# x loads moved to two hardware queues, and both halves of a weight load on one semaphore

**Profile.** One profiled execution on the slowest core, in us unless ns is written; L12 is line 12 of the kernel. 1 busy time (PEld: TensorE's weight loads), 2 busy tenths in 40 slices (PEclk: granted clock), 3 DMA queues, 4 the chain that ended last, 5 costly groups with the idle time before them and its releaser, 6 DMA issues.

```text
span 1684.3 us, 25908 instructions; the slowest of 8 cores (1660.6 to 1684.3 us)
## 1 busy us (share of the span) xinstructions
PE 1109.7 (66%) x9240; PEld 870.6 (52%) x9240; DVE 602.2 (36%) x861; ACT 356.5 (21%) x1185; POOL 80.6 (5%) x96
## 2 busy tenths in 40 slices
PE   0111369788988988879431221699999999999700
PEld 0100157566776766667310110477777777777600
DVE  2576663455445555542635444100000000000580
ACT  2112212112222222112232323222222222222200
POOL 2000000000000000000000000000000000000141
PEclk9999999899999999999755555699999999999955
DMA  9913325667776676771543353123422422422399
GB/s 229 303 50 100 51 81 134 162 170 175 176 180 173 154 178 165 169 164 60 138 163 125 127 149 150 51 51 63 89 51 54 98 51 51 93 59 51 105 296 347
DMA packets 39997, 220.41 MB, mean 131 GB/s; under 512 B 4850, under 2 KB 4866, under 8 KB 21442
## 3 DMA queue, kind: packets, MB, share of 16 engines
q0 software_dynamic: 11792, 84.46, 25.4%
q1 hardware_dynamic: 23330, 100.74, 18.5%
q10 hardware_dynamic: 4752, 33.56, 5.4%
HBM read 252.86 MB, written 33.55 MB: 170 GB/s over the span
## 4 chain that ended last, share of the span: by engine, by line
PE 38%; DVE 27%; DMA 20%; issue 8%; ACT 3%; DVEq 1%; ACTq 0%; POOLq 0%; POOL 0%; SPq 0%
PE pm L382 31%; DMA mring<-mw 16%; DVE wmb L352 7%; DVE psj_i L307 6%; PE pt L216 5%; DVE sums_h L259 2%; ACT junk L532 2%; DMA mo<-x 2%; PE pm L396 2%; DVE xbst L274 1%; DMA y<-wmb 1%; DVE mo L546 1%; DVEq L688 1%; DVE cmp L570 1%; DVE mo L608 1%
## 5 line engine op out<-in xcount | busy, mean ns | idle before, releaser
L382 PE MATMUL pm<-wmb,fm 128*128 128x256 bf16 x8192 | 955.1, 276 | 38.3 <-PE pt L590 0.2
L382 PEld LDWEIGHTS pm<-wmb,fm 128*128 128x128 bf16 x8192 | 792.5, 99 | 178.2 <-issue 80.0
L402 ACT ACTIVATE mo<-pm 128x256 bf16<-128x256 f32 x256 | 98.6, 385 | 821.0 <-PE pm L389 443.7
L307 DVE TENSOR_REDUCE psj_i<-mring 128x32 int32<-128x1024 int32 x128 | 156.2, 1220 | 254.5 <-DMA mring<-mw 247.5
L216 PE MATMUL pt<-identb,xbst 128*128 128x128 bf16 x288 | 45.0, 289 | 213.3 <-DVE xbst L274 179.0
L187 DVE TENSOR_REDUCE st_d<-acc_s 128x1 f32<-128x16 f32 x8 | 1.4, 170 | 490.5 <-ACT junk L410 489.8
L216 PEld LDWEIGHTS pt<-identb,xbst 128*128 128x128 bf16 x288 | 24.8, 115 | 233.5 <-issue 227.2
L352 DVE TENSOR_TENSOR wmb<-wmb,bmpj 128x4096 bf16<-128x4096 bf16 x32 | 141.6, 4425 | 5.5 <-DMA wmb<-bw 2.4
L216 PE MATMUL pt<-identb,mo 128*128 128x128 bf16 x224 | 39.7, 289 | 107.1 <-DVE mo L546 98.5
L410 ACT ACTIVATE junk<-pm 128x256 bf16<-128x256 f32 x256 | 98.6, 385 | 23.4
L216 PEld LDWEIGHTS pt<-identb,mo 128*128 128x128 bf16 x224 | 19.3, 115 | 127.5 <-issue 126.9
(11 more groups left out here) (120 smaller groups left out, 417.2 us busy)
## 6 DMA issues: line engine op xcount, KB each, us to landing
mring<-mw SPq DMA_DIRECT2D x128, 512.0 KB, 4.5
wmb<-bw POOLq DMA_DIRECT2D x32, 1024.0 KB, 13.8
wmb<-bu POOLq DMA_DIRECT2D x32, 1024.0 KB, 13.0
mo<-x POOLq DMA_DIRECT2D x12, 1024.0 KB, 29.0
xst<-x SPq DMA_DIRECT2D x10, 1024.0 KB, 6.7
xmid<-xst ACTq DMA_DIRECT2D x10, 1024.0 KB, 3.9
fm<-xmid SPq DMA_DIRECT2D x8, 1024.0 KB, 11.8
y<-fm ACTq DMA_DIRECT2D x8, 1024.0 KB, 15.6
```

Source lines behind the costliest of these rows:

```text
L307: return e.tensor_reduce(out=psj_i32[:, (j % 2) * 256 + pc * 32:(j % 2) * 256 + (pc + 1) * 32], in_=mring[idx % 2][:, :].rearrange("p (g w ...
L382: return e.matmul(bank[0:128, 0:NS], fm[:, k * 1024 + i * 128:k * 1024 + i * 128 + 128], wmb[wpar][:, k * NS:(k + 1) * NS], start=(k == 0) ...
L402: return e.activation(out=mo[:, i * 4096 + j * NS:i * 4096 + (j + 1) * NS], in_=bank[0:128, 0:NS], func=AF.Identity, accum_out=acc_s[:, i ...
```

**Timings so far.**

- time, median of 2 runs: 1687.39 us (1682.48 to 1692.3)
- profiled execution: 1685.84 us, span of its slowest core 1684.3 us
- busy of the span: PE 66%, DVE 36%, ACT 21%
- chain that ended last: PE 38%, DVE 27%, DMA 20%, of it `mring<-mw` 16%
- mask pieces, issue to landing: median 4.5 us, 128 loads on SyncE's queue
- weight halves, issue to landing: median 13.8 us (first phase), 13.0 us (second), 32 loads each
- x halves, issue to landing: median 29.0 us into `mo`, GpSimd's queue; 6.7 us into `xst` later, SyncE's queue
- weight slices issued, first phase: from 296.11 to 744.60 us, 12 periods, 37.4 us each
- PE busy from 300 to 690 us: 336.7 of 390 us, granted clock 0.95

**Computes.**

```python
x = x + layernorm(einsum('bsk,nk->bsn', layernorm(x), w) + bias)
#   w = weight, with each 32x32 block zeroed where its mask block sums to 0
# second half, h = layernorm(x) of the new x:
logits  = h @ gate_w.T + expert_bias          # 4 experts
one_hot = one_hot(argmax(logits))
base    = einsum('bth,oh->bto', h, W_up)
z       = einsum('nh,erh->ner', h, lora_A)    # rank 8
delta   = einsum('neh,ne->nh', einsum('ner,ehr->neh', z, lora_B), one_hot)
x = x + layernorm(base + delta)
# x: 8192 x 4096 f32; weight, mask, W_up: 4096 x 4096
```

**Modification.** The x loads of the layernorm phase go to SyncE's queue (first half) and ScalarE's queue (second half) instead of GpSimd's. They stand in these engines' streams where they are recorded, behind the mask loads and the squares. The two halves of a weight load use one semaphore, `dW0` or `dW1`, by the slice's buffer; the second has no waits of its own except the recorder's, for the first half's landing. The matmuls no longer wait for the first half by name.

```diff
-                for n in ("dC", "dM0", "dM1", "dW0", "dW1", "dV0", "dV1",
-                          "dX0", "dX1",
+                for n in ("dC", "dM0", "dM1", "dW0", "dW1", "dX0", "dX1",
...
-                t_d = E("gpsimd", fd, waits=w, inc=semn, amt=16)
+                t_d = E("sync" if h == 0 else "scalar", fd, waits=w, inc=semn, amt=16)
...
-            base_w = [main_tok.get((j - 2, TC - 1)),
-                      wm_tok.get(j - 2)] + list(extra_waits)
             for hh in range(2):
                 def fd(e, j=j, hh=hh, hbm=hbm, par=par):
                     return e.dma_start(out=wmb[par][:, hh * 4096:(hh + 1) * 4096],
                                       in_=hbm[j, :, hh * 4096:(hh + 1) * 4096])
-                toks.append(E("gpsimd", fd, waits=list(base_w),
-                              inc=("dW%d" % par) if hh == 0 else ("dV%d" % par),
-                              amt=16))
+                toks.append(E("gpsimd", fd,
+                              waits=[main_tok.get((j - 2, TC - 1)),
+                                     wm_tok.get(j - 2)] + list(extra_waits) if hh == 0 else [],
+                              inc="dW%d" % par, amt=16))
...
                 w = [wm_tok.get(j) if phase == 3 else cast_tok[j],
-                     None if phase == 3 else cast_half_tok[j][0],
                      tr_done[i][-1] if phase == 3 else None,
```

**After the run.** About level: a run takes 0.31% less time than it did.

The changed kernel takes 1680.37 us (median of 43 runs) against 1685.71 us (42 runs) for the kernel before: ratio 0.9969, 95% interval 0.9957 to 0.9981. That is 5 us faster, inside the range and far from the 1650 us forecast.

The account below looks back on a forecast made before the run. VectorE's mask chain, not TensorE, was taken to pace the first matmul phase. 1687 us minus 49 there plus 9 in the layernorm phase, second matmul phase unchanged, gave 1647; predicted 1650 us, range 1618 to 1698.

Parts of the forecast that it names:

- -49 forecast: First matmul phase: weight halves issued one after the other save 49 us over 14 slices.
- splitting the load would let a pair through: First matmul phase: between the weight halves the queues are free, so a mask pair lands about 6 us earlier.
- the 3.5 us for each of 14 slices: First matmul phase: saving taken per slice, from a period of about 37.4 us that can't go below 32.1.
- the strongest way to the other side: First matmul phase: second mask pair meets second weight half, losing the gain; kernel 1710 us; slower by over 2%: 0.10.
- +9 forecast: Layernorm phase: moving the x loads off GpSimd's queue costs 9 us in all.
- about 9 us each: Layernorm phase, chunks 2 and 4: x halves behind eight mask pieces and ScalarE's square cost about 9 us per chunk.
- the rest of the sum, -9: Layernorm phase: savings set against the late chunks, 7 us on the first mask wait and 2 us on chunk 0.
- chunk 0 would come 2 us sooner: Layernorm phase: chunk 0 of x arrives perhaps 2 us sooner once off GpSimd's queue.
- 7 us off for the first mask: Layernorm phase: first long mask wait of 9.32 us may shrink by 7, as x halves no longer pile up ahead.
- in time for its masking: First matmul phase: second weight half ends near 20 us, before its masking 36 us after issue.

**Why the prediction had the mechanisms right and the sizes wrong.**

**The measured outcome.** The kernel got only 5 us faster (ratio 0.9969) because two effects nearly cancel. Weight halves loaded one after the other shorten the first matmul phase, 580.7 to 554.2 us in the mean of the cores (-26.5). The x loads on SyncE's and ScalarE's queues lengthen the layernorm phase, 228.3 to 249.2 us (+20.9). Each was run alone: with only the shared semaphore the first matmul phase fell by 20.2 us and the kernel took 1665.84 us (ratio 0.986); with only the x loads moved the layernorm phase grew by 22.6 us and the kernel took 1699.54 us (1.006). The forecast was 1687 - 49 + 9 = 1647; with the two terms as measured it is 1687 - 26.5 + 20.9 = 1681.

**The weight halves: mis-sized, -49 forecast, -26.5 measured (-20.2 alone).** I had read that mask pieces starve while a weight load is under way, and that splitting the load would let a pair through. It does: VectorE's long wait for mask pieces, 11.32 and 9.95 us in two slices before, became 7.66 and 2.93 in one slice and 4.17 and 3.85 in the next. The failed step is the 3.5 us for each of 14 slices; measured are 26.5 / 14 = 1.9. The sum counted the pair that gets through and had no term for the next one, although I had named its meeting with the second half as the strongest way to the other side. That is what happened: the piece issued at 370.67 landed at 379.2, right behind the second half (378.4), in 8.5 us; pieces that met no weight load took 4.1 us. It took back part of the gain and not, as in that rival, all of it. Leaving the second halves out, with all else as in the changed kernel, brought the phase to 523.1 us and the slice to 32.5 us. That is 57.6 us below before, 4.1 a slice: the 3.5 us were to be had only with a second half that costs nothing, and it cost 31 us (by what lands behind it or by its bytes, which no run separated).

**The x loads: mis-sized, +9 forecast, +20.9 measured.** The mechanism for chunks 2 and 4 (first half behind the mask pieces, second behind ScalarE's square) was right, and so was about 9 us each: on the profiled core the apply step of chunk 2 fell 8 us further behind and that of chunk 4 10 to 11. The step that failed was the rest of the sum, -9. I forecast that chunk 0 would come 2 us sooner; it came 7 us later, since the same order, load, square, load, holds for it: VectorE waited 10.43 us for its second half. And I took 7 us off for the first mask. Its long wait did shrink, 9.32 to 2.65 us, but each of the following pieces waited longer (2.83 and 2.56 us for the last two, 1.57 and 1.68 before), so the whole mask of slice 0 gained 4 us, and the mask of slice 1, at nothing in the forecast, lost 3. On this core the steps add up to 7 - 4 + 8 + 3 + 11 = 25 us, as its phase shows (228.8 to 254.1).

One cause stands behind most of it: an issue placed in ScalarE's stream behind a square that itself waits for a transfer. With the second halves on SyncE's queue as well, and nothing else different, the phase took 229.8 us and the kernel 1657.82 us, although in chunks 2 and 4 both halves then still stood behind the mask pieces. With all loads issued early on the same two queues it took 225.4 us. So it wasn't the queues, and the place behind the mask pieces can have cost some 4 us at most. The Trainium skill, "DMA: Bandwidth & Descriptors", section "Issuing engines are not separate DMA queues", says that transfers started by different engines share the same DMA engines and that spreading them saves only issue time; the run with both halves on one queue agrees: it gave up the second queue, and its layernorm phase was 19.4 us shorter than with two.

**Why a mask piece lands only behind a weight half** stays open, though it has a quarter of the half's bytes in HBM. The Trainium skill, "DMA: Bandwidth & Descriptors", section "Queues, rings and completion order", says that a DMA engine takes turns between queues packet by packet, and also that the semaphore increment of a transfer is ordered behind all earlier writes of that DMA engine, across its queues. Turns of equal size would let the small transfer finish early; the landings here, 369.2 behind 368.0 and 379.2 behind 378.4, fit the second rule. But the turns need not be equal: over the run GpSimd's queue moved 67.68 MB in 9488 packets, 7.1 KB each, and SyncE's 109.13 MB in 24482, 4.5 KB each (the profile's counts). No run separated the two.

**What was right.** The second matmul phase and the rest did not move (864.5 to 864.1 us). The second half was in time for its masking: VectorE waited 10.7 us for weights after, 2.4 before, and all of the 10.7 stand at the last slice, where no mask pieces are left to sum. The direction was right, and 1680 us lay in the range of 1618 to 1698, but a saving of 37 us was forecast and 5 came.

**What to carry to other kernels.**

A DMA issue in the stream of a computing engine starts when that engine gets there (here at 98.77 us, behind a square that had waited until 96.69): before moving loads to such a queue, read off which instructions stand ahead of them and what those wait for; a load behind the use of the load before it turns two overlapped transfers into a chain. When a profile names one engine's wait for small transfers beside a large one, ask of each part of a split large transfer which small ones it will meet, not only of the first. And judge a change with two parts by stages: here a gain of 27 us was nearly hidden by a loss of 21.

**What the runs showed that I had not expected.**

- Mask pieces of 512 KB on SyncE's queue land 3.6 to 5.3 us after their issue when no weight half is under way. Beside one, four pieces shared the landing and not the time it took: the piece issued at 395.6 us took 5.2 us and those of 360.5, 402.4 and 429.7 took 8.7, 9.4 and 9.9, and they landed 1.3, 1.2, 0.9 and 0.7 us behind the weight half (399.5, 368.0, 410.9 and 438.9).
- The first matmul phase also came out shorter where its own code was unchanged: 573.8 us against 580.7 with the x loads moved alone, and 554.2 against 560.5 to 560.6 between kernels with the same weight loads (both x halves on SyncE and the changed kernel against the shared semaphore alone and the early loads). In the second comparison it isn't the later start, since with both x halves on SyncE the phase started at 229.8 us; in the first, where it started at 250.9 us, that isn't excluded. The cause of these 6 to 7 us stays open; they are also of the size of the differences between cores in one run (567 to 590 us in the kernel before).
- A gap of TensorE can cost more than its length. After 2.81 us of waiting (390.5 to 393.3 us) the next block of 32 matmuls took 5.21 us instead of 3.65. The windows of the trace after (stretch, us, then busy us of PE, PEld, DVE, ACT, POOL; then granted clock, DMA share, GB/s) show the clock:

```profile
393.60:399.00 5.40, 5.32 (x33) 3.89 (x33) 2.92 (x3) 0.00 (x0) 0.00 (x0) 0.69 0.99 200
399.00:403.00 4.00, 3.85 (x34) 3.15 (x33) 1.89 (x2) 0.95 (x4) 0.53 (x1) 1.00 0.86 255
```

In the block behind the gap the granted clock is 0.69 in the mean, part of it at the lower of the two levels (1.2 GHz), and 1.00 (2.4 GHz) from the next block on: 1.6 us behind this gap. Not every gap does it: in the kernel before, a block behind 5.09 us of waiting took 6.07 us, one behind 1.77 us the usual 3.65.

```profile
343.87 0.37 PE L324 MATMUL pk<-psj_bf,gmatb 128*128 128x256 bf16 x1 [5.09 <-DVE psj_bf L318]
...
344.39 6.07 PE L382 MATMUL pm<-wmb,fm 128*128 128x256 bf16 x32
...
380.53 0.27 PE L324 MATMUL pk<-psj_bf,gmatb 128*128 128x256 bf16 x1 [1.77 <-DVE psj_bf L318]
...
380.95 3.65 PE L382 MATMUL pm<-wmb,fm 128*128 128x256 bf16 x32
```
